# Softmax scores of a windowed-attention kernel: inverse roots, scaling and maximum moved between engines, and the issue order rewritten

## Chip, cores, metric

One Trainium2 chip, all 8 NeuronCores, one launch. The metric is the device time in microseconds (us) of the slowest core, as the median of the runs. Each core has five engines with their own instruction streams, which meet only through semaphores: PE (TensorE), ACT (ScalarE), DVE (VectorE), POOL (GpSimd) and SP (SyncE, here only a queue of DMAs).

## What is computed

Input x is (4, 1024, 128). A first stage is a one-head causal attention of width 128 with residual and layer norm. A second stage runs 6 layers, each an attention layer and a feed-forward layer with residuals; a last layer norm ends it. Cut to what matters here:

```python
def attn_layer(x, Wqkv, qs, ksc, Wo):           # 16 heads of 64
    q, k, v = split(x @ Wqkv)
    q = l2norm(q) * qs;  k = l2norm(k) * ksc    # t / max(norm(t), 1e-12), per token and head
    q = rotary(q); k = rotary(k)                # q*cos*scale + rotate_half(q)*sin*scale
    sim = q @ k.T * 8.0                         # window of 32 tokens and the 32 before it
    attn = softmax(where(mask, -max, sim))
    return (attn @ v) @ Wo
def ffn_layer(x, g, b, W1, b1, W2, b2):
    h = layernorm(x) * g + b;  a, gate = split(h @ W1 + b1)
    return a * gelu(gate) @ W2 + b2
```

## The kernel before

Each core takes 640 tokens of one batch (its own, with some recomputed ahead of them, so that no core needs another): 5 tiles of 128 tokens a layer, 30 tiles (T = 0 to 29) in the 6 layers. Everything after the first stage is one software pipeline, written out by hand: each engine's stream is a loop over steps s, and in it each piece of work is called for the tile (or feed-forward chunk) that is so many steps behind s. Only the differences between such offsets and the order within one step mean anything; an engine goes through its list strictly in order and waits at the semaphore of each piece.

The way of a tile: ACT `fetch` rounds x into a high part and DVE `fetch` makes the low part (L1016, L1017). PE `project_k`, `project_q` (L619 to L621, three products each) fill PSUM banks 2, 3 and 0, 1. ACT `square_k`, `square_q` (L845, L850) square them, DVE `sum_k`, `sum_q` (L1068, L1073) sum 64 columns a head, `floor_k`, `floor_q` (L1077, L1081) clamp. POOL `norm_k`, `norm_q` (L472, L477) raise the 16 sums to the power -0.5. DVE `rotate_k`, `rotate_q` (L1036, L1040) multiply the projections in PSUM by the rotary tables into two buffers, POOL `add_k`, `add_q` (L481, L485) add them. k is multiplied by its inverse norm on DVE (`scale_k`, L1086), q isn't: its inverse norm goes into the exponential as a scale. PE `turn_q`, `turn_k` transpose in halves of 4 blocks (L598), ACT copies them out (L828, L868), PE `scores` (L659) makes two halves in banks 4 and 5, on top of a mask product (L655). DVE `top` (L1092) takes the maximum of 64 columns a head from PSUM, `bias` (L1100) multiplies it by minus the inverse norm, and ACT `exps` (L894) runs one exponential for each head, as scale and bias differ by head: 16 a tile.

```python
for n in range(HALF * j, HALF * (j + 1)):
    e = nc.scalar.activation(prob[:, n * DH:(n + 1) * DH], banks(4, 2)[:, n * DH:(n + 1) * DH], ACT.Exp,
                             bias=nb[:, T % 2, n:n + 1], scale=rn[:, T % 2, 0, n:n + 1])
```

Then DVE `total` (L1111) and `inverse`, PE `turn_p`, ACT `copy_p`, PE `weigh` (L671) with the values that 16 DMAs a tile have laid out, DVE `share` (L1122), PE `turn_o`, ACT `copy_o`, PE `outputs` (L680), DVE `add_x` (L1127).

The feed-forward runs on chunks of 2, 2 and 1 tiles (256, 256 and 128 columns), begun at steps 4, 6 and 8 of a layer, so that three of five steps carry one: DVE `shift`, PE `mean`, DVE `centre`, POOL `squares` (L490), PE `variance`, DVE `add_eps`, POOL `deviation` (L496), DVE `diagonal`, PE `spread` (L701), DVE `normed`, ACT `gain`, DVE `low_part` (L1164), PE `up` in three pieces (L714 to L716), ACT `gates` (Gelu, L913), DVE `hidden` (L1169), PE `down` (L725), DVE `add_y` (L1176). The next layer's weights are loaded by SP and ACT, rounded on ACT (L332) and split on POOL (L339). PSUM banks 6 and 7 are a ring for everything transposed and for the values: each use waits until the copy of the use before in its bank is done (`take_ring`). Bank 4 is shared by mean, variance and spread with the scores, banks 2, 3 and 0 by `up` and `down` with the projections.

`rest_of_first` is the end of the first stage; in the loops before, it stands a few pieces into the first tiles (POOL at s = -1, PE and DVE at s = 1).

Of the kernel before, what the change touches and what calls it, by code (L numbers as in the profile page):

```python
# [44 lines left out]
QK_SCALE = 8.0  # L45
SLOTS = 2
# [10 lines left out]
def build(nc, t):  # L57
    ctx = ExitStack()
    with ctx:
# [55 lines left out]
        mx = sb("mx", [P, 2, HEADS])  # L115
        nb = sb("nb", [P, 2, HEADS])
# [78 lines left out]
        STEPS = range(-3, ALL + 9)  # L195
# [182 lines left out]
        with nc.Block() as block:  # L378
# [50 lines left out]
            def _(pool):  # L429
# [73 lines left out]

                for s in STEPS:
                    at_weights(s - 4, split_weights, W1_PIECE)
                    at_tile(s - 3, norm_q)
                    if s == -1:
                        rest_of_first()
                    at_weights(s - 3, split_weights, Q_PIECE)
                    at_weights(s - 2, split_weights, V_PIECE)  # L510
                    at_chunk(s - 5, last_deviation)
                    at_weights(s - 3, split_weights, K_PIECE)
                    at_tile(s - 2, add_k)
                    at_tile(s - 2, add_q)
                    at_tile(s - 2, norm_k)
                    at_chunk(s - 1, squares)
                    at_chunk(s - 1, deviation)

            @block.tensor
            def _(pe):  # L520
# [126 lines left out]
                def scores(T, j):  # L647
# [14 lines left out]
                    mm.then_inc(s_done, 1)  # L662

# [76 lines left out]
                for s in STEPS:  # L740
                    at_chunk(s - 3, last_turn)
                    at_tile(s - 1, project_q, 1)
                    if s == 1:
                        rest_of_first()
                    at_tile(s - 3, weigh)
                    at_tile(s - 2, turn_q, 1)
                    at_chunk(s - 1, up, 0)
                    at_chunk(s - 1, up, 1)
                    at_tile(s - 3, turn_o, 0)
                    at_tile(s - 2, scores, 0)  # L750
                    at_tile(s - 3, turn_o, 1)
# [585 lines left out]
```

## Time and profile before

| | us |
|---|---|
| median of 3 runs | 683.07 |
| lowest and highest of them | 682.84, 687.04 |
| span of the profiled execution, slowest core (core 6) | 680.5 |
| spans of the 8 cores | 678.2 to 680.5 |
| mean granted TensorE clock of the dies | 0.959, 0.960 |

The profile is of one execution. Its span runs from the first to the last instruction of the core; that execution has no other time of its own, and the median of the runs is 2.6 us above the span. Busy times are sums over the core; PE's records overlap each other, since matmuls are pipelined, so PE's issue is read from the starts of neighbouring rows.

### The profile page before, as it was taken

The numbers are of one execution on the slowest core, as the hardware profiler recorded it, in microseconds if no ns is written. First come the engines' busy times: TensorE is split into PE (matmuls) and PEld (weight loads), VectorE is DVE, ScalarE is ACT, GpSimd is POOL, SyncE is SP. The second block draws the span as 40 slices with busy tenths as digits, with TensorE's granted clock in tenths as the row PEclk, the third lists the DMA queues.
The fourth block names the chain that finished last, engine by engine and source line by source line (L and its number), as shares of the span: only waits on it lengthen the run. The fifth ranks groups of instructions, "written<-read, shape, count | busy, mean of one in ns | idle before, by whom it ended". The sixth has DMA issues, their size and how long they took to land.

```text
span 680.5 us, 18068 instructions; the slowest of 8 cores (678.2 to 680.5 us)
## 1 busy us (share of the span) xinstructions
PE 573.6 (84%) x6585; PEld 463.4 (68%) x6615; DVE 562.1 (83%) x932; ACT 521.1 (77%) x1115; POOL 421.2 (62%) x204
## 2 busy tenths in 40 slices
PE   5776788989889979889789888899888889889784
PEld 2554667767677757677667677777677777677673
DVE  0867788989988989998989898988898988989443
ACT  3534878979879979889979789979788879788731
POOL 7637676676676675766665776766675765656201
PEclk9987799989989999999999999999899999999975
DMA  8222323253432242433243333253323222222200
GB/s 222 77 78 67 97 73 87 63 106 79 114 94 66 60 112 73 114 95 73 67 111 87 95 87 75 79 113 98 81 74 75 63 56 71 59 59 53 63 1 19
DMA packets 34592, 55.10 MB, mean 81 GB/s; under 512 B 9806, under 2 KB 14156, under 8 KB 34508
## 3 DMA queue, kind: packets, MB, share of 16 engines
q1 hardware_dynamic: 31258, 50.45, 29.6%
q10 hardware_dynamic: 3250, 3.52, 1.8%
q8 instruction: 54, 0.88, 0.6%
q14 instruction: 30, 0.25, 0.1%
HBM read 22.14 MB, written 0.33 MB: 33 GB/s over the span
## 4 chain that ended last, share of the span: by engine, by line
PE 41%; DVE 29%; issue 14%; POOL 7%; ACT 2%; DVEq 1%; POOLq 0%; ACTq 0%
PE ps L598 9%; PE ps L671 8%; DVE t L1040 6%; PE ps L619 4%; POOL rn L472 4%; DVE t L1036 4%; DVE mx L1092 4%; PE ps L621 4%; PE ps L620 4%; DVE nb L1100 3%; DVE ss L1068 3%; PE ps L680 3%; DVE gl L1169 3%; POOL sqc L490 2%; PE ps L725 2%
## 5 line engine op out<-in xcount | busy, mean ns | idle before, releaser
L894 ACT ACTIVATE prob<-ps,nb,rn 128x64 f32<-128x64 f32 x480 | 149.5, 430 | 24.1 <-DVE nb L1100 23.4
L472 POOL TENSOR_TENSOR rn<-ss,half 128x16 f32<-128x16 f32 x30 | 87.3, 2909 | 87.5 <-DVE ss L1077 87.4
L477 POOL TENSOR_TENSOR rn<-ss,half 128x16 f32<-128x16 f32 x30 | 87.2, 2906 | 21.3 <-DVE ss L1081 21.3
L485 POOL TENSOR_TENSOR t<-t 128x1024 f32<-128x1024 f32 x30 | 71.2, 2373 | 31.6 <-DVE t L1040 31.5
L598 PE MATMUL ps<-ident,t 128*128 128x128 f32 x480 | 72.9, 280 | 18.6 <-ACT vsb L874 15.6
L481 POOL TENSOR_TENSOR t<-t 128x1024 f32<-128x1024 f32 x30 | 74.0, 2466 | 23.2 <-DVE t L1040 23.2
L1036 DVE TENSOR_TENSOR t<-ps,rot 128x1024 f32<-128x1024 f32 x60 | 73.2, 1219 | 17.0 <-ACT sq L845 10.6
L598 PEld LDWEIGHTS ps<-ident,t 128*128 128x128 f32 x480 | 55.1, 142 | 38.7 <-issue 28.8
L1040 DVE TENSOR_TENSOR t<-ps,rot 128x512 f32<-128x512 f32 x120 | 76.7, 680 | 0.0
L868 ACT COPY kpad<-ps 64x512 f32<-64x512 f32 x120 | 69.2, 577 | 2.6 <-PE ps L598 1.1
L659 PE MATMUL ps<-kpad,qT 128*32 128x128 f32 x1920 | 66.6, 281 | 4.4
L619 PE MATMUL ps<-wqk_lo,xs_hi 128*128 128x512 f32 x120 | 57.6, 480 | 6.0 <-DVE xs_lo L1017 6.0
L659 PEld LDWEIGHTS ps<-kpad,qT 128*32 128x32 f32 x1920 | 50.0, 111 | 18.2 <-issue 18.1
L680 PEld LDWEIGHTS ps<-oT,wo 128*128 128x128 f32 x480 | 59.7, 196 | 2.8 <-issue 0.2
L671 PE MATMUL ps<-vbd,pT 128*32 128x128 f32 x1920 | 60.1, 278 | 0.3 <-DVE ysh L1159 0.3
L680 PE MATMUL ps<-oT,wo 128*128 128x128 f32 x480 | 60.1, 280 | 0.0
L671 PEld LDWEIGHTS ps<-vbd,pT 128*32 128x32 f32 x1920 | 52.1, 112 | 11.1 <-issue 11.1
L1100 DVE SCALAR_TENSOR_TENSOR nb<-mx,rn 128x8 f32<-128x8 f32 x60 | 53.8, 896 | 5.9
L828 ACT COPY pT<-ps 128x512 f32<-128x512 f32 x60 | 34.5, 600 | 29.7 <-PE ps L598 29.5
L598 PE MATMUL ps<-ident,on 128*128 128x128 f32 x240 | 39.3, 288 | 18.6 <-DVE on L1122 18.6
L828 ACT COPY oT<-ps 128x512 f32<-128x512 f32 x60 | 35.1, 585 | 20.0 <-PE ps L598 19.4
L621 PE MATMUL ps<-wqk_hi,xs_hi 128*128 128x512 f32 x120 | 50.2, 418 | 0.0
(130 smaller groups left out, 1422.1 us busy)
## 6 DMA issues: line engine op xcount, KB each, us to landing
vbd<-vsb SPq DMA_DIRECT2D x480, 64.0 KB, 2.0
raw<-in_wqkv SPq DMA_DIRECT2D x18, 512.0 KB, 4.0
rot<-in_rot SPq DMA_DIRECT2D x6, 640.0 KB, 4.8
wo<-in_wo ACTq DMA_DIRECT2D x5, 512.0 KB, 4.2
raw<-in_w SPq DMA_DIRECT2D x6, 341.0 KB, 3.3
qk_sc<-in_qk_sc SPq DMA_DIRECT2D x6, 128.0 KB, 6.1
w<-in_w ACTq DMA_DIRECT2D x5, 128.0 KB
t<-in_xT SPq DMA_DIRECT2D x1, 512.0 KB, 3.6
```

The source lines that it names most:

```text
L472: nc.gpsimd.tensor_tensor(rn[:, T % 2, 1, :], ss[:, T % 2, 1, :], half[:, :], ALU.pow).then_inc(k_norm, 1)
L477: nc.gpsimd.tensor_tensor(rn[:, T % 2, 0, :], ss[:, T % 2, 0, :], half[:, :], ALU.pow).then_inc(q_norm, 1)
L598: mm = nc.tensor.transpose(ps[:, bank, m * P:(m + 1) * P], src[:, o:o + P], ident[:, :])
L619: nc.tensor.matmul(ps[:, bank, :], xs_hi[:, T % 2, :], lo, start=True, stop=False)
L621: return nc.tensor.matmul(ps[:, bank, :], xs_hi[:, T % 2, :], hi, start=False, stop=True)
L659: mm = nc.tensor.matmul(ps[w * WIN:(w + 1) * WIN, 4 + j, (m % 4) * P:(m % 4 + 1) * P], qT[:, T % 2, m, w * WIN:(w + 1) * WIN], kpad[:, m, ...
L671: mm = nc.tensor.matmul(ps[w * WIN:(w + 1) * WIN, 4 + m // 4, (m % 4) * P:(m % 4 + 1) * P], pT[:, m, w * WIN:(w + 1) * WIN], vbd[:, T % 2, ...
L680: mm = nc.tensor.matmul(ps[:, 1, 0:P], wo[:, m, :], oT[:, m, :], start=(m == 0), stop=(m == PAIRS - 1))
L894: e = nc.scalar.activation(prob[:, n * DH:(n + 1) * DH], banks(4, 2)[:, n * DH:(n + 1) * DH], ACT.Exp, bias=nb[:, T % 2, n:n + 1], scale=r ...
L1036: nc.vector.tensor_tensor(by_head(t1[:, g, :]), src, cos, ALU.mult).then_inc(done, 1)
L1040: nc.vector.tensor_tensor(by_head(t2[:, g, :])[:, :, e:e + DH // 2], src[:, :, DH // 2 - e:DH - e], sin, ALU.mult).then_inc(done, 1)
L1100: nc.vector.scalar_tensor_tensor(out=nb[:, T % 2, heads], in0=mx[:, T % 2, heads], scalar=-1.0, in1=rn[:, T % 2, 0, heads], op0=ALU.mult, ...
```

## The change

Five edits and a new order:

1. POOL's two `pow` instructions a tile (`norm_k`, `norm_q`) go. DVE makes one guess for q and k together from the bits of the sums (`guess`, 128x32, after one joint `floor` in place of two), and POOL refines it in 3 Newton steps of 4 instructions (`norms`, 128x32 each), every one of which waits for the one before by the semaphore `stepped`.
2. q is multiplied by its inverse norm on POOL (`scale_q`, 128x1024), and `turn_q` waits for that.
3. `bias` goes; `top` writes the negated maximum as rounded fp32, and PE adds it to the scores in PSUM with one product of a rounded identity and the maxima, each repeated over 64 columns (`lower`, 128x512, twice a tile).
4. `exps` is one exponential of 512 columns a half, without scale and bias: 2 a tile.
5. The order of all four compute engines' loops is rewritten, and `rest_of_first` now stands ahead of every tile's pieces. SP's list is as before.

The diff, cut: declarations and semaphores are mostly left out, and of the four loops the new order alone is shown (the old ones are printed above).

```diff
+identr = sb("identr", [P, P], F32R)
+nmax = sb("nmax", [P, 2, HEADS], F32R)
+nt = sb("nt", [P, 2 * HEADS])
...
-    def norm_k(T):
-        pool.wait_ge(k_low, T + 1)
-        after(pool, k_ready, T - 1)
-        nc.gpsimd.tensor_tensor(rn[:, T % 2, 1, :], ss[:, T % 2, 1, :], half[:, :], ALU.pow).then_inc(k_norm, 1)
-
-    def norm_q(T):
-        pool.wait_ge(q_low, T + 1)
-        after(pool, exp_done, 2 * (T - 1))
-        nc.gpsimd.tensor_tensor(rn[:, T % 2, 0, :], ss[:, T % 2, 0, :], half[:, :], ALU.pow).then_inc(q_norm, 1)
+    def norms(T):
+
+        x, y = both(ss, T), both(rn, T)
+        pool.wait_ge(guessed, T + 1)
+        for i in range(NEWTON):
+            after(pool, stepped, NEWTON_OPS * T + 4 * i)
+            nc.gpsimd.tensor_tensor(nt[:, :], y, y, ALU.mult).then_inc(stepped, 1)
+            pool.wait_ge(stepped, NEWTON_OPS * T + 4 * i + 1)
+            nc.gpsimd.tensor_tensor(nt[:, :], nt[:, :], x, ALU.mult).then_inc(stepped, 1)
+            pool.wait_ge(stepped, NEWTON_OPS * T + 4 * i + 2)
+            nc.gpsimd.tensor_scalar(nt[:, :], nt[:, :], -0.5, 1.5, ALU.mult, ALU.add).then_inc(stepped, 1)
+            pool.wait_ge(stepped, NEWTON_OPS * T + 4 * i + 3)
+            nc.gpsimd.tensor_tensor(y, y, nt[:, :], ALU.mult).then_inc(stepped, 1)
...
+    def scale_q(T):
+        pool.wait_ge(q_added, T + 1)
+        pool.wait_ge(stepped, NEWTON_OPS * (T + 1))
+        nc.gpsimd.tensor_tensor(by_head(t1[:, 0, :]), by_head(t1[:, 0, :]), per_head(rn[:, T % 2, 0, :]), ALU.mult).then_inc(q_ready, 1)
...
     for s in STEPS:
+        at_tile(s - 20, add_k)
+        at_tile(s - 20, add_q)
+        at_tile(s - 20, norms)
+        at_chunk(s - 19, squares)
+        at_tile(s - 20, scale_q)
+        at_weights(s - 21, split_weights, W1_PIECE)
+        if s == -3:
             rest_of_first()
+        at_chunk(s - 19, deviation)
+        at_weights(s - 19, split_weights, V_PIECE)
+        at_chunk(s - 26, last_deviation)
+        at_weights(s - 19, split_weights, K_PIECE)
+        at_weights(s - 21, split_weights, Q_PIECE)
...
     def turn_q(T, j):
-        pe.wait_ge(q_added, T + 1)
+        pe.wait_ge(q_ready, T + 1)
         turn("q", T, j, t1[:, 0, :])
...
+    def lower(T, j):
+
+        if T == 0:
+            pe.wait_ge(identr_ready, 1)
+        pe.wait_ge(top_ready[j], T + 1)
+        top = nmax[:, T % 2, HALF * j:HALF * (j + 1)]
+        nc.tensor.matmul(ps[:, 4 + j, :], identr[:, :], per_head(top, HALF), start=False, stop=True,
+                         skip_group_check=True).then_inc(lowered, 1)
...
     for s in STEPS:
+        at_chunk(s - 19, last_turn)
+        at_chunk(s - 16, down)
+        at_tile(s - 17, lower, 1)
+        at_tile(s - 16, values, 0)
+        if s == -3:
             rest_of_first()
+        at_chunk(s - 15, mean)
+        at_tile(s - 16, values, 1)
+        at_tile(s - 15, project_k)
+        at_tile(s - 17, turn_p, 0)
+        at_chunk(s - 15, variance)
+        at_tile(s - 15, project_q, 0)
+        at_tile(s - 16, turn_q, 0)
+        at_tile(s - 17, turn_p, 1)
+        at_tile(s - 16, turn_k, 0)
+        at_chunk(s - 15, spread)
+        at_tile(s - 16, turn_k, 1)
+        at_tile(s - 15, project_q, 1)
+        at_tile(s - 17, weigh)
+        at_tile(s - 16, turn_q, 1)
+        at_chunk(s - 15, up, 0)
+        at_chunk(s - 15, up, 1)
+        at_tile(s - 16, scores, 0)
+        at_tile(s - 17, turn_o, 0)
+        at_tile(s - 17, turn_o, 1)
+        at_tile(s - 16, scores, 1)
+        at_tile(s - 16, lower, 0)
+        at_chunk(s - 15, up, 2)
+        at_tile(s - 17, outputs)
...
-        act.wait_ge(nb_ready[j], T + 1)
+        act.wait_ge(lowered, 2 * T + j + 1)
         act.wait_ge(s1_pv, TILES)
-        for n in range(HALF * j, HALF * (j + 1)):
-            e = nc.scalar.activation(prob[:, n * DH:(n + 1) * DH], banks(4, 2)[:, n * DH:(n + 1) * DH], ACT.Exp,
-                                     bias=nb[:, T % 2, n:n + 1], scale=rn[:, T % 2, 0, n:n + 1])
-        e.then_inc(exp_done, 1)
+        nc.scalar.activation(prob[:, j * 512:(j + 1) * 512], ps[:, 4 + j, :], ACT.Exp).then_inc(exp_done, 1)
...
     for s in STEPS:
+        at_tile(s - 8, copy_k, 1)
+        at_tile(s - 7, carry_k)
+        at_tile(s - 8, copy_q, 1)
+        at_weights(s - 6, round_weights, K_PIECE)
+        at_chunk(s - 7, gates, 0)
+        at_tile(s - 9, copy_o, 0)
+        at_tile(s - 6, fetch_one_of, 1)
+        at_tile(s - 9, copy_o, 1)
+        at_chunk(s - 7, gates, 1)
+        at_chunk(s - 7, gates, 2)
+        at_tile(s - 8, exps, 0)
+        at_tile(s - 6, fetch_one_of, 2)
+        at_tile(s - 6, fetch_one_of, 4)
+        at_weights(s - 8, round_weights, W1_PIECE)
+        at_tile(s - 6, fetch_one_of, 0)
+        at_weights(s - 7, round_weights, Q_PIECE)
+        at_tile(s - 8, exps, 1)
+        at_tile(s - 7, copy_v, 0)
+        at_tile(s - 5, fetch_one_of, 3)
+        at_chunk(s - 7, next_ff)
+        at_tile(s - 9, next_wo)
         if s == -3:
             rest_of_first()
+        at_tile(s - 6, square_k)
+        at_tile(s - 8, copy_p, 0)
+        at_tile(s - 7, copy_q, 0)
+        at_tile(s - 8, copy_p, 1)
+        at_weights(s - 6, round_weights, V_PIECE)
+        at_tile(s - 7, copy_k, 0)
+        at_chunk(s - 6, gain)
+        at_tile(s - 6, square_q)
...
-    def floor_k(T):
+    def floor(T):
         dve.wait_ge(k_summed, T + 1)
-        nc.vector.tensor_scalar_max(ss[:, T % 2, 1, :], ss[:, T % 2, 1, :], 1e-24).then_inc(k_low, 1)
-
-    def floor_q(T):
         dve.wait_ge(q_summed, T + 1)
-        nc.vector.tensor_scalar_max(ss[:, T % 2, 0, :], ss[:, T % 2, 0, :], 1e-24).then_inc(q_low, 1)
+        nc.vector.tensor_scalar_max(both(ss, T), both(ss, T), 1e-24).then_inc(low, 1)
+
+    def guess(T):
+
+        dve.wait_ge(low, T + 1)
+        after(dve, q_ready, T - 1)
+        after(dve, k_ready, T - 1)
+        nc.vector.tensor_scalar(both(rn, T).bitcast(I32), both(ss, T).bitcast(I32), -0.5, RSQRT_GUESS,
+                                ALU.mult, ALU.add).then_inc(guessed, 1)
 
     def scale_k(T):
         dve.wait_ge(k_added, T + 1)
-        dve.wait_ge(k_norm, T + 1)
+        dve.wait_ge(stepped, NEWTON_OPS * (T + 1))
         nc.vector.tensor_tensor(by_head(t1[:, 1, :]), by_head(t1[:, 1, :]), per_head(rn[:, T % 2, 1, :]), ALU.mult).then_inc(k_ready, 1)
 
     def top(T, h):
 
         dve.wait_ge(s_done, 2 * T + h + 1)
-        after(dve, nb_ready[h], T - 1)
-        nc.vector.tensor_reduce(mx[:, T % 2, HALF * h:HALF * (h + 1)], by_head(ps[:, 4 + h, :]), AX.X, ALU.max).then_inc(mx_ready[h], 1)
-
-    def bias(T, h):
-
-        dve.wait_ge(q_norm, T + 1)
-        after(dve, exp_done, 2 * (T - 1))
-        dve.wait_ge(mx_ready[h], T + 1)
-        heads = slice(HALF * h, HALF * (h + 1))
-        nc.vector.scalar_tensor_tensor(out=nb[:, T % 2, heads], in0=mx[:, T % 2, heads], scalar=-1.0, in1=rn[:, T % 2, 0, heads],
-                                       op0=ALU.mult, op1=ALU.mult).then_inc(nb_ready[h], 1)
+        nc.vector.tensor_reduce(nmax[:, T % 2, HALF * h:HALF * (h + 1)], by_head(ps[:, 4 + h, :]), AX.X, ALU.max,
+                                negate=True).then_inc(top_ready[h], 1)
...
     for s in STEPS:
+        at_tile(s - 16, add_x)
+        at_chunk(s - 14, add_y)
+        at_tile(s - 13, fetch_one_of, 1)
+        at_tile(s - 13, fetch_one_of, 2)
+        at_chunk(s - 13, shift)
+        at_tile(s - 13, fetch_one_of, 4)
+        at_tile(s - 13, fetch_one_of, 0)
+        at_chunk(s - 32, last_normed)
+        at_chunk(s - 13, centre)
+        at_tile(s - 15, total)
+        at_tile(s - 13, next_rot)
+        at_tile(s - 15, inverse)
+        at_chunk(s - 17, last_sum)
+        at_tile(s - 14, copy_v, 1)
+        at_chunk(s - 13, add_eps)
+        at_tile(s - 14, scale_k)
+        at_tile(s - 12, fetch_one_of, 3)
+        at_chunk(s - 13, diagonal)
+        at_tile(s - 13, sum_k)
+        at_chunk(s - 13, normed)
+        at_tile(s - 13, rotate_k0)
+        at_tile(s - 13, rotate_k1)
+        at_chunk(s - 13, low_part)
+        at_tile(s - 15, share)
+        at_tile(s - 13, rotate_q0)
+        at_tile(s - 13, rotate_q1)
+        if s == -3:
             rest_of_first()
+        at_chunk(s - 13, hidden, 0)
+        at_tile(s - 14, top, 0)
+        at_tile(s - 13, sum_q)
+        at_tile(s - 13, floor)
+        at_tile(s - 13, guess)
+        at_chunk(s - 13, hidden, 1)
+        at_chunk(s - 13, hidden, 2)
+        at_tile(s - 14, top, 1)
```

`both(ap, T)` is the 32 columns of a tile's k and q sums side by side, `RSQRT_GUESS` is 0x5F3759DF as a number, `per_head` repeats each head's value over its 64 columns.

## Rows read from the trace of the kernel before

**Rows 1.** Windows view, 280 to 380 us: PE, PEld, DVE, ACT, POOL busy; clock, DMA, GB/s.

```profile
280.00:380.00 100.00, 87.31 (x1079) 71.28 (x1084) 90.44 (x145) 85.64 (x184) 67.48 (x31) 1.00 0.35 89
```

**Rows 2.** DVE's timeline, 300 to 420 us: start, length, instruction, idle before it.

```profile
307.73 0.29 DVE L1127 TENSOR_TENSOR yT<-ps,xT 128x128 f32<-128x128 f32 x1 [0.27 <-PE ps L680]
...
329.72 0.29 DVE L1127 TENSOR_TENSOR yT<-ps,xT 128x128 f32<-128x128 f32 x1 [0.71 <-PE ps L680]
...
348.06 0.28 DVE L1127 TENSOR_TENSOR yT<-ps,xT 128x128 f32<-128x128 f32 x1
...
370.04 0.29 DVE L1127 TENSOR_TENSOR yT<-ps,xT 128x128 f32<-128x128 f32 x1 [0.72 <-PE ps L680]
...
387.70 0.28 DVE L1127 TENSOR_TENSOR yT<-ps,xT 128x128 f32<-128x128 f32 x1
...
407.45 0.29 DVE L1127 TENSOR_TENSOR yT<-ps,xT 128x128 f32<-128x128 f32 x1 [0.27 <-PE ps L680]
```

**Rows 3.** PE's timeline, 300 to 400 us.

```profile
305.75 1.95 PE L680 MATMUL ps<-oT,wo 128*128 128x128 f32 x16
...
325.67 1.53 PE L725 MATMUL ps<-gl,w 128*128 128x256 f32 x6 [1.27 <-DVE gl L1169]
...
327.74 1.95 PE L680 MATMUL ps<-oT,wo 128*128 128x128 f32 x16
...
368.06 1.95 PE L680 MATMUL ps<-oT,wo 128*128 128x128 f32 x16
...
379.16 0.66 PE L598 MATMUL ps<-ident,on 128*128 128x128 f32 x4 [0.93 <-DVE on L1122]
...
383.59 1.95 PE L680 MATMUL ps<-oT,wo 128*128 128x128 f32 x16
```

**Rows 4.** Costliest groups of the page: count, busy us, mean ns, idle before and releaser.

```profile
L894 ACT ACTIVATE prob<-ps,nb,rn 128x64 f32<-128x64 f32 x480 | 149.5, 430 | 24.1 <-DVE nb L1100 23.4
L472 POOL TENSOR_TENSOR rn<-ss,half 128x16 f32<-128x16 f32 x30 | 87.3, 2909 | 87.5 <-DVE ss L1077 87.4
...
L1100 DVE SCALAR_TENSOR_TENSOR nb<-mx,rn 128x8 f32<-128x8 f32 x60 | 53.8, 896 | 5.9
L828 ACT COPY pT<-ps 128x512 f32<-128x512 f32 x60 | 34.5, 600 | 29.7 <-PE ps L598 29.5
```

**Rows 5.** POOL's timeline, start of the layers and middle.

```profile
50.56 2.34 POOL L485 TENSOR_TENSOR t<-t 128x1024 f32<-128x1024 f32 x1
...
321.99 2.38 POOL L485 TENSOR_TENSOR t<-t 128x1024 f32<-128x1024 f32 x1 [1.29 <-DVE t L1040]
```

**Rows 6.** DVE's timeline at the same two moments.

```profile
51.38 1.55 DVE L1077 TENSOR_SCALAR ss<-ss 128x16 f32<-128x16 f32 x1
...
322.76 1.63 DVE L1100 SCALAR_TENSOR_TENSOR nb<-mx,rn 128x8 f32<-128x8 f32 x1
```

**Rows 7.** POOL's timeline: two lone short products, of 128 and of 256 columns.

```profile
389.62 0.40 POOL L490 TENSOR_TENSOR sqc<-xc 128x128 f32<-128x128 f32 x1
...
644.79 0.62 POOL L490 TENSOR_TENSOR sqc<-xc 128x256 f32<-128x256 f32 x1 [9.73 <-DVE xc L1140]
```

**Rows 8.** Chain of waits, 333 to 345 us: start, length, what.

```profile
333.87 0.87 PE ps L598 x8
334.74 0.23 PE ps L619
...
335.44 1.93 PE ps L671 x64
...
340.03 1.21 DVE t L1036
341.24 1.19 DVE t L1040 x2
342.44 0.61 DVE mx L1092
...
344.84 1.21 DVE ss L1068
```

More of the change, by code:

```diff
@@ L20 @@
 F32R = mybir.dt.float32r
+I32 = mybir.dt.int32
 ALU = mybir.AluOpType
@@ L45 @@
 QK_SCALE = 8.0
+RSQRT_GUESS = float(0x5F3759DF)
 SLOTS = 2
@@ L193, in build @@
         PIECE_STEP = {K_PIECE: -4, Q_PIECE: -3, W1_PIECE: -2, V_PIECE: 0}
-        STEPS = range(-3, ALL + 9)
+        STEPS = range(-3, ALL + 36)
         def tile_at(s, behind):
@@ L249, in by_tile, with both @@
             return ap.rearrange("p (i c) -> p i c", i=TILES)
+        def both(ap, T):
+            return ap[:, T % 2, :, :].rearrange("p g h -> p (g h)")
         def per_head(ap, n=HEADS):
@@ L740, in _ @@
                 for s in STEPS:
-                    at_chunk(s - 3, last_turn)
-                    at_tile(s - 1, project_q, 1)
-                    if s == 1:
-                        rest_of_first()
[L745 to L751, printed above, removed]
@@ L752, in _ @@
-                    at_chunk(s - 1, up, 2)
-                    at_tile(s - 2, scores, 1)
-                    at_chunk(s - 1, down)
-                    at_tile(s - 1, values, 0)
-                    at_tile(s - 3, outputs)
-                    at_tile(s - 1, values, 1)
-                    at_tile(s - 1, turn_q, 0)
-                    at_chunk(s, mean)
-                    at_tile(s, project_k)
-                    at_tile(s - 2, turn_p, 0)
-                    at_chunk(s, variance)
-                    at_tile(s - 2, turn_p, 1)
@@ L764, in _ @@
-                    at_tile(s, project_q, 0)
-                    at_tile(s - 1, turn_k, 0)
-                    at_chunk(s, spread)
-                    at_tile(s - 1, turn_k, 1)
+                    at_chunk(s - 19, last_turn)
[3 more added lines that the diff above has]
+                    if s == -3:
+                        rest_of_first()
+                    at_chunk(s - 15, mean)
+                    at_tile(s - 16, values, 1)
@@ L792, in _ @@
                 nc.scalar.copy(vnat[:, :, :].rearrange("p k c -> p (k c)"), banks(6, 2)).then_inc(s1_v, 1)
+                nc.scalar.copy(identr[:, :], ident[:, :]).then_inc(identr_ready, 1)
                 round_up(act, 0, K_PIECE)
@@ L1066, in sum_k @@
                     dve.wait_ge(k_squared, T + 1)
-                    after(dve, k_norm, T - 1)
+                    after(dve, stepped, NEWTON_OPS * (T - 1))
                     nc.vector.tensor_reduce(ss[:, T % 2, 1, :], by_head(sq[:, 1, :]), AX.X, ALU.add).then_inc(k_summed, 1)
@@ L1217, in _ @@
-                    at_chunk(s - 1, normed)
-                    at_tile(s - 1, rotate_k0)
-                    at_tile(s - 1, rotate_k1)
-                    at_tile(s - 3, inverse)
-                    at_chunk(s - 1, low_part)
-                    at_tile(s - 3, share)
-                    if s == 1:
-                        rest_of_first()
-                    at_chunk(s - 3, last_sum)
-                    at_tile(s - 1, rotate_q0)
-                    at_tile(s - 1, rotate_q1)
-                    at_tile(s - 2, top, 0)
@@ L1229, in _ @@
-                    at_tile(s - 2, bias, 0)
-                    at_chunk(s - 1, hidden, 0)
-                    at_chunk(s - 1, hidden, 1)
-                    at_chunk(s - 1, hidden, 2)
-                    at_tile(s, fetch_one_of, 3)
-                    at_tile(s - 1, sum_k)
-                    at_tile(s - 2, top, 1)
-                    at_chunk(s - 1, add_y)
-                    at_tile(s - 2, bias, 1)
-                    at_tile(s - 1, floor_k)
-                    at_tile(s - 1, sum_q)
@@ L1240, in _ @@
-                    at_tile(s - 3, add_x)
-                    at_tile(s, fetch_one_of, 0)
-                    at_chunk(s, shift)
-                    at_tile(s, fetch_one_of, 1)
-                    at_tile(s, fetch_one_of, 2)
+                    at_tile(s - 16, add_x)
[4 more added lines that the diff above has]
+                    at_tile(s - 13, fetch_one_of, 4)
```

69 lines of the change are left out of this document (9 added, 60 removed).

## Prediction

> **What bounds the kernel now.** I read the windows first. In steady work DVE is busy 90.4 us of 100, PE 87.3, ACT 85.6, POOL 67.5, at a full clock [rows 1]. No engine is full, two are near it. Then DVE's timeline, for the length of the five steps of a layer, from one `add_x` to the next [rows 2]: 22.0, 18.3, 22.0, 17.7 and 19.7 us, together 99.7. The two long ones carry a chunk of 256 columns, the last one that of 128, the other two none. So six layers are 598 of the 680.5 us, and what a change is worth is what it takes from these three kinds of step.
>
> PE's timeline gives PE's own work in a step without a chunk, from `outputs` to `outputs`: 15.53 us less a wait of 0.93, 14.6 [rows 3]. Five of these are 73. PE's busy time is 87.0 in 99.7 us by rows 1, so the chunks add 14 a layer, some 5.6 for one of 256 columns and 2.8 for that of 128. A long step took 21.99 with one wait of 1.27 for `hidden` in it [rows 3]: it is close to PE's work of 20.2. A plain step is 3 us above it: there the turn from engine to engine sets the time, and DVE's queue above all.
>
> A stall in that queue is the third thing to see. `bias` works on 8 columns and takes 896 ns in the mean [rows 4]: 1.63 us at 322.76 [rows 6], and it ends as POOL's `add_q` (321.99 for 2.38) ends [rows 5]. One `floor_k` (16 columns, started at 51.38) took 1.55 us [rows 6], and ended as `add_q` of 50.56 ended at 52.90. So a DVE instruction that works from SBUF to SBUF can be held until POOL's product is through. The Trainium skill (GPSIMD Engine Reference, 8. Key points) says that GpSimd shares its SBUF interfaces with VectorE and collides with DVE instructions that have two SBUF inputs or run in a 2-port mode. `floor`, `guess` and `scale_k` are of these kinds, so the rule speaks against this change in two places, both priced below from the rows.
>
> **The change, part by part, for a tile.**
>
> ACT. 16 exponentials of 64 columns, 5.0 us of busy time a tile (149.5 / 30, rows 4), become 2 of 512. A copy of 512 columns from PSUM takes 0.60 [rows 4]; I take that: 1.2 us, so 3.8 less. ACT falls from 85 to some 66 us of 100 and cannot bound; beyond this it only makes the probabilities ready about 3.8 us earlier for a given maximum.
>
> DVE. Two `bias` go, 1.8 us (2 x 0.896). Two `floor` become one and a `guess` comes: nothing, if not held. But both now stand right behind `top` and `sum_q` (0.61 + 1.21, rows 8), and `add_q` starts with the end of `rotate_q` and lasts 2.4: `floor` is held for some 0.6 us, the stall of `bias` come back at a third. Net 1.2 less a tile.
>
> PE. Two `lower` of 512 columns. Products of that width stand 0.23 apart in a run [rows 8]; alone, behind another shape, more. Between 0.23 and 0.5 each I take 0.35: 0.7 more, 15.3 for a plain step. `lower` also makes a new turn from DVE to PE to ACT, which ACT's 3.8 us pay for.
>
> POOL. Two pows of 2.91 go [rows 4]. `scale_q` comes, as wide as `add_q`: 2.4 (if the repeated operand is no dearer). Then 12 small instructions, each waiting for the last. Nothing like them is in the trace. The lone product of 128 columns takes 0.40, that of 256 0.62 [rows 7]; on that line one of 32 columns is 0.24, and with a twentieth of a us for the semaphore (an estimate) about 0.29. From below, 12 at DVE's 0.17 a step are 2.0 us; from above, 12 at 0.40 with 0.08 are 5.8. I take 3.5, by the line. In sum POOL's busy time stays: -5.8 + 2.4 + 3.5.
>
> The order. What decides is that q's path is now one chain through POOL, once around for each tile. From the end of `rotate_q` of one tile to that of the next:
>
> - `add_q` 2.4; then `floor` and `guess`, which it held, 0.45; the 12 steps 3.5; `scale_q` with its semaphore 2.5: 8.85
> - PE, in its new order: `turn_q` half 0, `turn_p` half 1, both `turn_k`, 16 blocks at 0.87 for 8 [rows 8], 1.75, with 0.4 for the PSUM ring; `project_q` half 1 is 3 products, 0.7; `weigh` 1.93 + 0.1 [rows 8]: 4.9
> - DVE: `share` 1.2 and a semaphore, 1.3, then `rotate_q` 1.21 + 1.19 [rows 8]: 3.7
>
> together 17.45. To this comes the second collision. `scale_q` on POOL and `scale_k` on DVE both wait for the last of the 12 steps, and hold each other. If DVE goes first, `scale_q` starts 1.15 later; if POOL does, DVE is held 2.4, but that is off the loop, save some 0.4. By the same row durations DVE reaches `scale_k` within 0.5 us of the last step, so it can fall either way: I add 0.45. A plain step becomes 17.9, against 18.3 and 17.7 before: nothing gained. A step with 128 columns has `squares` (0.4), `normed` and `low_part` on the same chain: 18.7, from 19.7. In a long step that chain takes about 19.4, under PE's work of 15.3 + 5.6 = 20.9; with 0.1 for waits 21.0, from 22.0.
>
> A layer: 2 x 21.0 + 18.7 + 2 x 17.9 = 96.5, from 99.7: -3.2, and six times that -19.2. At the start `rest_of_first` now precedes everything. Before, tile 0's `add_q` came soon after it, at 50.56 [rows 5], as k was rotated ahead of it; now k's rotation (2.4) follows it, and then the Newton chain in place of a pow, 0.6 longer: 3 us later. The shorter exponentials give back some 2 of them at once (1.9 a half). +1. The tail keeps its chain (feed-forward of the last chunk): the last normalizations come later in the list but beside other work, 0. Weight splits on POOL (2.4 each) stand behind `scale_q` and before the next `add_k`, where the loop leaves 4 us: 0, and 2.4 a piece if that cover went.
>
> 680.5 - 19.2 + 1 = 662.3 for the span, and with the 2.6 us between span and median 664.9. I say 664.
>
> If DVE's `floor` were not held, the loop would be 0.4 shorter and the sum 7 us lower. By the skill's rule it is held, and the row at 51.38 agrees.
>
> **Rivals.**
>
> A: the chain through POOL hides. If the small steps cost about 0.2 each, or start-to-start less than their length, the loop falls to 16 us or less and PE bounds every step: 5 x 15.3 + 14 + 2 of waits = 92.5 a layer, -7.2, in all 641. For it: memory of 32 columns is little, and DVE's 16-column instruction takes 0.17. Against: POOL's shortest product in rows 7 is 0.40. The same time would come about if PE's queue has slack at places where I have charged the ring.
>
> B: slower. The 12 serial steps cost 4.5 (0.375 each) and DVE's `scale_k` wins the tie each time. A plain step is then 17.45 + 1 + 1.15 = 19.6, one of 128 columns 20.3, a long one 21.5: 102.5 a layer, +2.8, and 680.5 + 17 + 1 + 2.6 = 701. It decides from a layer of 99.7: at 3.9 us for the 12 steps with DVE first, at 5.1 with POOL first. For it: two waits put into the one loop that is already at the length of the plain steps. Against: short rows lie on the line to 0.24.
>
> C: hardly a change. Everything as forecast, but DVE wins each tie: plain 18.6, 128 columns 19.2, long 21.0, 98.4 a layer, -7.8 in all, 677. This is the case in which the change doesn't do what it says: work leaves ACT, which did not bound, and what `bias` gave back is spent on `floor` and `scale_k`.
>
> **How the numbers follow.** The forecast has 0.46, A 0.24, C 0.14, B 0.16. About 1% (7 us) is what a measurement of this kernel can tell from no change: under 676 is faster, over 690 slower. The forecast and A give almost all of faster, with part of C: 0.71. C and the upper end of the forecast give 0.13 for within 1%, B with a little of C 0.16 for slower. The range reaches down past A's 641, as the lower end of the small steps allows, to 636, and up into B to 694, where its decisive point is passed but not its full price.
>
> **What would show it.** In the profile after: DVE's `add_x` rows at 21.0, 17.9 and 18.7 apart in place of those of rows 2. POOL's 12 small rows 0.25 to 0.33 from start to start, 3.5 in all. `floor` at 0.7 in the mean and ending with `add_q`; `scale_k` or `scale_q` longer than 1.2 or 2.4 by the other. PE waiting before `turn_q` half 0 for `scale_q` in plain steps only; ACT some 110 us less busy. Wrong: plain steps at PE's 15 to 16 us (then A), small steps over 0.36 apart (then B), or long steps that stay at 22, by a wait for `low_part` or `hidden` that I priced too low.

## The result, and the profile after

The changed kernel takes 729.27 us (median), the kernel before 684.64 in the same comparison: ratio 1.066, interval 1.062 to 1.070. Slower by 6.6%, where 664 was forecast. The steps of a layer, again on DVE's timeline, from `add_x` (now L1149) to `add_x`; beside [rows 2]:

```profile
330.20 0.29 DVE L1149 TENSOR_TENSOR yT<-ps,xT 128x128 f32<-128x128 f32 x1 [0.43 <-PE ps L706]
...
355.76 0.29 DVE L1149 TENSOR_TENSOR yT<-ps,xT 128x128 f32<-128x128 f32 x1
...
376.81 0.29 DVE L1149 TENSOR_TENSOR yT<-ps,xT 128x128 f32<-128x128 f32 x1 [0.43 <-PE ps L706]
...
400.22 0.29 DVE L1149 TENSOR_TENSOR yT<-ps,xT 128x128 f32<-128x128 f32 x1
...
420.04 0.29 DVE L1149 TENSOR_TENSOR yT<-ps,xT 128x128 f32<-128x128 f32 x1 [0.33 <-PE ps L706]
```

25.6, 21.1, 23.4 and 19.8 us, and 18.7 for the step with 128 columns (another layer: 25.9, 22.4, 21.9, 19.7, 18.7). The last is the forecast to the tenth. The steps with 256 columns are up to 5 us longer than the forecast's 21.0, the plain ones 2 to 5 longer than 17.9. The windows view of the changed kernel, 280 to 380 us, stands beside [rows 1], with the same columns:

```profile
280.00:380.00 100.00, 87.79 (x1060) 70.60 (x1059) 86.09 (x129) 64.49 (x106) 56.74 (x82) 0.98 0.33 84
```

In these 100 us ACT is 21 us lighter, POOL 11, DVE 4, PE as before, and the clock is 0.98. But a layer now lasts 108.6 us and not 99.7, so a share of 100 us says little of the work. Over the whole span ACT's busy time fell from 521.1 to 419.4 us and POOL's from 421.2 to 397.0, while PE's rose from 573.6 to 606.2 (the rows of `lower` are 29.9 us; 30 of 60 mask products, some 12 us, have no row in the trace of before). DVE's went from 562.1 to 566.2, although two `bias` a tile are gone: an instruction that is held counts as busy, so held time stands in these sums as work. The chain of waits names the place: `diagonal` (L1173), 3% of the whole, was no item before. Three timelines and a windows view of the changed kernel show what happens around it. On POOL's, the deviation (pow) and the split of the next layer's K weights:

```profile
337.72 1.62 POOL L513 TENSOR_TENSOR rstd<-var,half 128x2 f32<-128x2 f32 x1 [2.19 <-DVE var L1167]
339.30 2.34 POOL L347 TENSOR_TENSOR wqk_lo<-raw,wqk_hi 128x1024 fp32r<-128x1024 f32 x1
```

On DVE's, `scale_k` and `diagonal`, which has both inputs in SBUF and 256 columns:

```profile
337.56 1.21 DVE L1117 TENSOR_TENSOR t<-t,rn 128x1024 f32<-128x1024 f32 x1
339.37 2.56 DVE L1173 TENSOR_TENSOR sqc<-ident,rstd 128x256 f32<-128x256 f32 x1 [0.60 <-POOL rstd L513]
```

On PE's, `spread` (L727), which waits for it, and the `weigh` behind:

```profile
341.98 0.71 PE L727 MATMUL ps<-sqc,ones 128*128 128x128 f32 x4 [2.18 <-DVE sqc L1173]
...
343.98 3.32 PE L697 MATMUL ps<-vbd,pT 128*32 128x128 f32 x64
```

The deviation ends at 339.34, and both engines start at once: POOL the split, DVE the diagonal. The split ends at 341.64, the diagonal at 341.93 after 2.56 us in place of 0.43. PE stood for 2.2 us, and its next `weigh` (L697, 64 products) takes 3.32 us, not the 1.9 of [rows 8]. The windows view of the changed kernel, over PE's wait and what follows, has the reason; its last columns are granted clock, DMA share and GB/s:

```profile
343.40:347.30 3.90, 3.90 (x67) 2.91 (x66) 2.68 (x4) 3.70 (x6) 1.47 (x1) 0.56 0.71 204
347.30:349.00 1.70, 1.70 (x15) 1.70 (x16) 1.57 (x2) 0.97 (x3) 1.01 (x1) 1.00 0.33 83
```

Soon behind its wait PE was granted 0.56 of 2.4 GHz for 3.9 us, the lower level of 1.2 nearly all the time, and then full speed again. The 2.2 us of the stall bring 1.4 us more on this `weigh`.

That is not so each time. The diagonal was held nine times on this core, and the clock fell behind five of them. Here is one of the others, with its stall as long and the `weigh` inside the window (452.33, 1.96 us):

```profile
450.56 0.71 PE L727 MATMUL ps<-sqc,ones 128*128 128x128 f32 x4 [2.17 <-DVE sqc L1173]
...
450.50:455.00 4.50, 4.44 (x81) 3.76 (x82) 4.50 (x8) 2.91 (x5) 0.59 (x1) 1.00 0.61 177
```

The steps show what a fall costs. The first step of a layer with 256 columns is 24.1 us where the clock stayed and 24.7 to 25.9 where it fell, the second 21.9 and 23.4, the plain step between them 21.1 and 22.4 to 22.8. Nine falls in these steps come to some 13 us by these differences (an estimate), of the 45 that were lost. Over the middle of the run the granted clock was 0.99 in the kernel before; the windows view has, for the changed kernel and for the last repaired one (number 9 below):

```profile
110.00:620.00 510.00, 441.04 (x5081) 356.01 (x5079) 432.12 (x630) 319.95 (x528) 298.75 (x406) 0.96 0.30 78
...
110.00:620.00 510.00, 480.65 (x5782) 390.01 (x5784) 435.04 (x710) 360.57 (x595) 336.00 (x455) 1.00 0.33 85
```

The deviation itself took 1.62 us, where 0.70 would do: DVE's `scale_k` (337.56 to 338.77) held it. POOL is held by DVE as DVE by POOL.

The second place is the low part of x, in the plain step behind. POOL's timeline of the changed kernel there, with `scale_q` and the split of W1:

```profile
357.69 1.90 POOL L502 TENSOR_TENSOR t<-t,rn 128x1024 f32<-128x1024 f32 x1
359.55 1.67 POOL L347 TENSOR_TENSOR w_lo<-raw,w_hi 128x682 fp32r<-128x682 f32 x1
```

And DVE's, with the two low parts:

```profile
358.24 1.50 DVE L1042 TENSOR_TENSOR xs_lo<-xT,xs_hi 64x128 fp32r<-64x128 f32 x1 [0.69 <-ACT xs_hi L848]
359.76 1.60 DVE L1043 TENSOR_TENSOR xs_lo<-xT,xs_hi 64x128 fp32r<-64x128 f32 x1
```

`scale_q` (L502) runs to 359.59, the split of W1 to 361.22. The two low parts, 0.28 us each when alone, end at 359.74 and 361.36, one behind each. `project_k` waits for them, and starts 2.8 us late, as PE's timeline has it:

```profile
361.42 0.50 PE L636 MATMUL ps<-wqk_lo,xs_hi 128*128 128x512 f32 x1 [2.78 <-DVE xs_lo L1043]
```

What the forecast had priced is there as well. From the groups by line and shape of the changed kernel: count, then busy us, mean ns, idle before and releaser:

```profile
L502 POOL TENSOR_TENSOR t<-t,rn 128x1024 f32<-128x1024 f32 x30 | 60.4, 2013 | 2.0
...
L1117 DVE TENSOR_TENSOR t<-t,rn 128x1024 f32<-128x1024 f32 x30 | 43.1, 1437 | 2.7 <-POOL rn L489 2.7
...
L489 POOL TENSOR_TENSOR rn<-rn,nt 128x32 f32<-128x32 f32 x90 | 22.7, 253 | 7.5
...
L353 DVE TENSOR_TENSOR rot<-rot,qk_sc 128x1280 f32<-128x1280 f32 x6 | 16.2, 2704 | 0.0
...
L1104 DVE TENSOR_SCALAR ss<-ss 128x32 f32<-128x32 f32 x30 | 13.8, 461 | 3.2
```

A Newton step's instructions take 219 to 253 ns, 12 of them from 310.69 to 314.48: 3.8 us by start and end, 3.5 in the forecast. `scale_q` is 1.9 when alone, 2.4 in the forecast. `floor` is held to 0.46 in the mean (0.7). `scale_k` is 1.44 in the mean and 1.22 when alone, but it was 1.43 in the kernel before as well. The rotary table's scaling (L353) is held too: 2.70 us in the mean, 1.75 in the kernel before, 1.48 when alone.

### The profile page after: what moved, and what is told of

The parts are those of the page before. It is cut to its first block, busy times and chain, and to the rows that moved or that the text cites. A ratio compares the mean times of both kernels' runs of the same rounds, so it can differ in the third digit from the quotient of the medians.

```text
span 727.6 us, 18016 instructions; the slowest of 8 cores (724.2 to 727.6 us)
## 1 busy us (share of the span) xinstructions
PE 606.2 (83%) x6675; PEld 485.0 (67%) x6675; DVE 566.2 (78%) x872; ACT 419.4 (58%) x696; POOL 397.0 (55%) x534
## 4 chain that ended last, share of the span: by engine, by line
PE 53%; DVE 20%; issue 11%; POOL 10%; ACT 3%; DMA 1%; DVEq 0%; SPq 0%; ACTq 0%; POOLq 0%
PE ps L615 12%; PE ps L697 7%; PE ps L676 5%; PE ps L706 5%; POOL t L502 3%; DVE sqc L1173 3%; PE ps L636 3%; DVE t L1066 3%; PE ps L638 3%; PE ps L637 3%; PE ps L751 3%; DVE t L1062 2%; POOL rstd L513 2%; DVE ss L1099 2%; PE ps L740 2%
## 5 line engine op out<-in xcount | busy, mean ns | idle before, releaser
L615 PE MATMUL ps<-ident,t 128*128 128x128 f32 x480 | 80.3, 296 | 25.1 <-ACT qT L857 8.8
L615 PEld LDWEIGHTS ps<-ident,t 128*128 128x128 f32 x480 | 57.6, 150 | 47.7 <-issue 25.9
L874 ACT ACTIVATE sq<-ps 128x1024 f32<-128x1024 f32 x30 | 30.8, 1025 | 77.1 <-PE ps L638 77.1
L697 PE MATMUL ps<-vbd,pT 128*32 128x128 f32 x1920 | 63.9, 289 | 0.7 <-DVE ysh L1181 0.7
L697 PEld LDWEIGHTS ps<-vbd,pT 128*32 128x32 f32 x1920 | 55.2, 117 | 13.5 <-issue 13.0
L502 POOL TENSOR_TENSOR t<-t,rn 128x1024 f32<-128x1024 f32 x30 | 60.4, 2013 | 2.0
L857 ACT COPY qT<-ps 128x512 f32<-128x512 f32 x60 | 35.2, 587 | 39.7 <-PE ps L615 38.5
L706 PEld LDWEIGHTS ps<-oT,wo 128*128 128x128 f32 x480 | 56.6, 192 | 1.8 <-issue 0.9
L922 ACT ACTIVATE prob<-ps 128x512 f32<-128x512 f32 x60 | 35.9, 598 | 30.2 <-PE ps L687 29.6
L637 PE MATMUL ps<-wqk_hi,xs_lo 128*128 128x512 f32 x120 | 51.0, 425 | 0.0
L636 PEld LDWEIGHTS ps<-wqk_lo,xs_hi 128*128 128x128 f32 x120 | 24.9, 207 | 37.3 <-DVE xs_lo L1043 34.8
```

What stands on the lines that cost most here:

```text
L502: nc.gpsimd.tensor_tensor(by_head(t1[:, 0, :]), by_head(t1[:, 0, :]), per_head(rn[:, T % 2, 0, :]), ALU.mult).then_inc(q_ready, 1)
L615: mm = nc.tensor.transpose(ps[:, bank, m * P:(m + 1) * P], src[:, o:o + P], ident[:, :])
L636: nc.tensor.matmul(ps[:, bank, :], xs_hi[:, T % 2, :], lo, start=True, stop=False)
L637: nc.tensor.matmul(ps[:, bank, :], xs_lo[:, T % 2, :], hi, start=False, stop=False)
L697: mm = nc.tensor.matmul(ps[w * WIN:(w + 1) * WIN, 4 + m // 4, (m % 4) * P:(m % 4 + 1) * P], pT[:, m, w * WIN:(w + 1) * WIN], vbd[:, T % 2, ...
L706: mm = nc.tensor.matmul(ps[:, 1, 0:P], wo[:, m, :], oT[:, m, :], start=(m == 0), stop=(m == PAIRS - 1))
```

## Experiments

Theory H: the loss is where the new order sets an SBUF product of POOL against one of DVE on the path. Rival L: it is the length of the serial chain on POOL. Each ratio is to the kernel before on the same chip. The runs were made on several chips, on which the kernel before took 682.5 to 684.6 us, so a difference of two runs' times is good to about 2 us.

**1. The diagonal goes first.** On the changed kernel:

```diff
+                def split_behind(s, k):
+                    f = feed_forward_at(s)
+                    if layer_beside(s if k == K_PIECE else s - 2, k) is not None and f is not None:
+                        pool.wait_ge(diag_ready, f + 1)
...
+                    split_behind(s - 19, K_PIECE)
                     at_weights(s - 19, split_weights, K_PIECE)
+                    split_behind(s - 19, Q_PIECE)
                     at_weights(s - 21, split_weights, Q_PIECE)
```

> The changed kernel, with one wait more: in the two steps of a layer in which a chunk of 256 columns and a weight split (K or Q, 2.34 us on POOL) fall together, POOL's split waits until DVE's diagonal is done. Theory H (the loss lies where the new order puts an SBUF product of POOL against one of DVE): diagonal falls from 2.56 to 0.43 us in those 10 steps, PE no longer idles 2 us before spread and no longer runs weigh at 3.3 in place of 1.95 us; 3.5 us for each of 10 steps, so 35 us less, about 694 (ratio to the kernel before 1.01 to 1.03). Rival L (the loss is the length of the serial chain on POOL, Newton steps and the scaling of q): the chain is as long as it was, and the time stays within 5 us of 729 (ratio 1.06).

708.17 us, ratio 1.037: 21 us back by a wait in two places of a layer. The diagonal as a group of this run:

```profile
L1181 DVE TENSOR_TENSOR sqc<-ident,rstd 128x256 f32<-128x256 f32 x12 | 5.1, 425 | 7.4 <-POOL rstd L519 7.4
```

Two `weigh` on PE's timeline of this run:

```profile
331.57 1.95 PE L705 MATMUL ps<-vbd,pT 128*32 128x128 f32 x64
...
374.09 1.96 PE L705 MATMUL ps<-vbd,pT 128*32 128x128 f32 x64
```

0.43 us and 1.95 us: both as expected. Of the 35 us that H gave, 21 came. The first step with 256 columns fell by some 4 us (25.9 to 22.0), the second by 2 (21.9 to 19.8), and the plain step between them rose by about 1 (22.4 to 23.6): there the low part's hold-up stood next in line. L alone is out.

**2. The low part before W1's split as well.**

```diff
+                def split_w1(l, k):
+                    pool.wait_ge(xs_ready, 2 * (l * TILES) + 2)
+                    split(pool, l, k)
...
-                    at_weights(s - 21, split_weights, W1_PIECE)
+                    at_weights(s - 21, split_w1, W1_PIECE)
```

> As the run with the diagonal first, and POOL's split of W1 (1.66 us, behind the scaling of q) also waits until DVE has made the low part of the next layer's first tile. Theory H: the second low-part product, 1.60 us in that step, falls to 0.29, five times, 6 to 7 us below the run with the diagonal first. Rival L: the same time as that run.

692.88 us, ratio 1.015: 15 us in five places, twice what was expected. The step lengths say where: one plain step of each layer falls from 22.4 to 23.8 us to 19.8. The second low part, 508 ns in the mean in the changed kernel, is in this run:

```profile
L1055 DVE TENSOR_TENSOR xs_lo<-xT,xs_hi 64x128 fp32r<-64x128 f32 x30 | 10.3, 344 | 0.9
```

The clock accounts for much of the rest: in run 1 PE stood 2.9 to 3.1 us for the low part in these five steps, and the clock fell to its lower level behind each of them; in this run it stood 1.5 us, and the clock fell behind none.

**3. The scaling of q on DVE**, `scale_q` in front of `scale_k` in DVE's loop, on the changed kernel.

```diff
-                    at_tile(s - 20, scale_q)
...
+                    at_tile(s - 14, scale_q)
                     at_tile(s - 14, scale_k)
```

> The changed kernel with the scaling of q moved from POOL to DVE, right ahead of the scaling of k. DVE gets 1.2 us a tile more, POOL 1.9 less. Theory H: the low part of x (held up to 1.4 us by POOL's scaling of q in the steps without a next chunk) and the scaling of k (2.2 in place of 1.2) are free, and deviation on POOL comes at once; DVE has idle time for the 1.2, so 10 to 20 us less, 710 to 719, with the diagonal still held by the splits. Rival L: the chain loses 0.6 a tile, 18 us less as well, but evenly over all steps. Rival D (DVE's queue bounds): 36 us more.

708.32 us, ratio 1.038: 21 us less. D is out; H and L both had about this. By the steps it isn't even: plain ones 19.7 and 18.8 (from 22.4 and 19.7), 128 columns 18.8 (18.7). Of those with 256 columns, the first fell to between 23.1 and 24.6 and the second rose from 21.9 to 23.8 in most layers. A chain shorter by the same amount for each tile doesn't give that; H's pattern is in the plain steps, and why the second long one rose was not looked into.

**4. Two Newton steps.** `NEWTON = 2`.

> The changed kernel with 2 Newton steps in place of 3 (the inverse roots are then less exact): the serial chain is 1.28 us shorter for each tile. Rival L: all of it comes back in each of 30 tiles, 38 us less, 691. Theory H: only the plain steps have this chain on the path that sets the end, and the chunk steps partly, 10 to 20 us less, 709 to 719.

703.48 us, ratio 1.031: 26 us less, between the two. Again the plain step, in which the low part had been held, gave 2.5 and that with 128 columns 0.7; some 6 us came at the first three tiles. A shorter chain also ends before DVE's low part comes, so this run doesn't tell the two apart; number 12 does.

**5. Numbers 1 to 3 together.**

> The run with the diagonal and the low part first (692.9 us), and the scaling of q on DVE ahead of the scaling of k. Theory H (what is left of the loss is the low part of x held by POOL's scaling of q, 1.2 to 1.6 us in the two plain steps of a layer, and a chain 0.6 us longer through POOL): plain steps fall from 19.8 to 18.5 and the time to about 680. Rival D (with the splits out of the way DVE bounds, at 1.2 us a tile more): 700 or more.

681.00 us, ratio 0.997. As H expected; the plain steps are 18.9 and 18.8.

**6. The scaling of q yields to the low part of the next tile**, on number 2:

```diff
                     pool.wait_ge(stepped, NEWTON_OPS * (T + 1))
+                    if T + 1 < ALL:
+                        pool.wait_ge(xs_ready, 2 * (T + 1) + 2)
```

> The run with the diagonal and the low part first, and POOL's scaling of q also waits until DVE has made the low part of the next tile. Theory H: in the two plain steps of a layer the low part takes 0.3 and 0.3 us in place of 1.5 to 1.9 in one of them, project_k starts 1.2 to 1.6 earlier, the scaling of q some 0.6 later: 0.6 to 1.2 us for each of 12 steps, 679 to 686. Rival: what decides the plain steps is the scaling of q itself, on its way to turn_q; then its delay costs as much as the low part gains, 690 to 696.

676.44 us, ratio 0.990, interval 0.988 to 0.992: 16 us less, more than H's 7 to 14, and now below the kernel before. The groups of this run: the two low parts, of all 30 tiles, and the scaling of the rotary table (L353):

```profile
L353 DVE TENSOR_TENSOR rot<-rot,qk_sc 128x1280 f32<-128x1280 f32 x6 | 16.2, 2703 | 0.0
...
L1056 DVE TENSOR_TENSOR xs_lo<-xT,xs_hi 64x128 fp32r<-64x128 f32 x30 | 10.1, 337 | 7.6 <-ACT xs_hi L862 7.4
...
L1057 DVE TENSOR_TENSOR xs_lo<-xT,xs_hi 64x128 fp32r<-64x128 f32 x30 | 8.7, 289 | 0.9
```

Plain steps are 18.5 and 18.4, that with 128 columns 18.7, one with 256 columns 19.8 and the other 21.4 to 23.2. The rival, that the delay of `scale_q` costs what the low part gains, is out.

**7. `scale_k` behind the diagonal**, on number 2: the line `at_tile(s - 14, scale_k)` moves behind `diagonal` in DVE's loop.

> The run with the diagonal and the low part first, and DVE scales k behind the diagonal in place of ahead of it. Theory H: POOL's pow for the deviation, 1.6 us beside the scaling of k, falls to 0.7, and in chunk steps the diagonal comes 0.9 earlier; 17 chunk steps, of which part is on the path: 5 to 12 us less, 681 to 688. Rival: k's transposes then wait for the scaling of k, which is 1 us later, and the time stays at 693 or rises.

707.09 us, ratio 1.034: 14 us more, the rival's way. The hold-ups went as H had said: the deviation takes 0.71 us in the mean in place of 1.55, `scale_k` 1.22 in place of 1.40. But DVE now idles 19 us in all in front of the diagonal (10 in number 2), with the longer `scale_k` still to come, and in one step of a layer PE waits 1.2 to 1.3 us for `scale_k`. So a hold-up taken away is not yet time won. To free a short instruction by moving a long one back was the wrong trade.

**8. The new arithmetic in the old order**, with the moves that its dependences ask for (told in the expectation).

> The new arithmetic (Newton steps, scaling of q on POOL, maximum subtracted on PE, 2 exponentials) in the loops of the kernel before, with the fewest moves that it needs: turn_q half 0 goes behind project_q half 0, lower stands behind scores half 1 and behind outputs, floor and guess behind sum_q, the scaling of k behind total. Theory H (the order carries the loss): 665 to 690, near the kernel before or below it. Rival L (the arithmetic carries it, by its chain through POOL): 710 to 730, near the changed kernel.

806.12 us, ratio 1.179. This expectation missed by far, and H falls in the form "the order carries the loss". PE's largest group of this run says why:

```profile
L615 PE MATMUL ps<-ident,t 128*128 128x128 f32 x480 | 93.6, 334 | 96.8 <-DVE t L1117 50.9 <-POOL t L502 41.8 <-ACT qT L857 3.4
```

97 us of PE's idle time is in front of the transposes, 51 of it for `scale_k`, 42 for `scale_q`. The old lists, with these moves, leave no room for a chain of 3.8 + 1.9 us between the sums and the transposes. The new order does. It is good for this arithmetic, but for some few meetings in it. (Another arrangement near the old one wasn't tried.)

**9. The rotary table moved**, on number 6: made for the next layer at a layer's third tile, behind `sum_k`.

```diff
-                    if i == TILES - 1 and l + 1 < LAYERS:
+                    if i == 2 and l + 1 < LAYERS:
...
                     at_tile(s - 13, sum_k)
+                    at_tile(s - 13, next_rot)
```

> The run with all three yields (676.4 us), and DVE's scaling of the next layer's rotary table (1.48 us alone, 2.85 where it stands, held by POOL's scaling of q) moved from the last tile of a layer to its third, between sum_k and rotate_k, where DVE waits 1.3 us for PE in any case. Theory H: the step of 21.9 to 23.2 us falls by 2 or more, five times, 664 to 668. Rival: that step is PE's, and the move gives less than 3 us.

667.77 us, ratio 0.978, interval 0.976 to 0.979. From the second layer on the long step is 19.9: a layer is 19.9 + 18.5 + 19.8 + 18.8 + 18.7 = 95.7 us, where the forecast had 96.5. The scaling of the table, 2.70 in the mean before, is now:

```profile
L353 DVE TENSOR_TENSOR rot<-rot,qk_sc 128x1280 f32<-128x1280 f32 x6 | 10.5, 1752 | 0.0
```

**10. The same kind of wait in the kernel before.**

```diff
                     pool.wait_ge(q_parts, 3 * T + 3)
+                    after(pool, nb_ready[0], T)
```

> The kernel before, with one wait: POOL's add_q of a tile starts only when DVE's bias of the tile before (half 0) is done. If hold-ups on the path of SBUF products are what the before kernel lost too, bias falls from 1.63 to 0.17 us, DVE is 1.5 us a tile less busy, add_q is 0.9 later under cover of turn_q's distance: 0.6 to 1.2 us a step less, 650 to 668. Rival: DVE's queue has the room, and add_q's delay reaches turn_q: 680 to 690.

667.11 us, ratio 0.977. `bias`, 896 ns in the mean in [rows 4], as one line's view has it:

```profile
L1101 DVE SCALAR_TENSOR_TENSOR nb<-mx,rn x60: 150/168/691, 65.6 to 625.4; 128x8 f32<-128x8 f32 x60
```

Its longest is now 0.69 us, in the kernel before 1.78; its median is as before. One wait in the old kernel gives as much as all of the change with its repairs.

**11. Without `lower`**, on number 6; the maximum is taken but not subtracted, and `exps` waits for it directly.

> The run with all three yields, without lower: the maximum is still taken but not subtracted, and the exponentials wait for it alone. It prices lower, which the prediction put at 0.7 us of PE a tile. If PE bounds the chunk steps, 0.6 to 0.7 us for each of 18 steps and little in the others, which the chain over POOL sets: 10 to 13 us less, 663 to 667. If the turn from DVE to PE to ACT is on the path as well, more than 20 less.

673.81 us, ratio 0.987: 2.6 us less. Neither side's size. A `lower` takes 0.3 to 0.4 us between its neighbours on PE, but in steps of 256 columns only 0.3 of 0.7 come back, in plain ones nothing to 0.2.

**12. Two Newton steps, on number 9.**

> The run with all yields and the rotary table moved (667.8 us), with 2 Newton steps in place of 3 (the inverse roots are then less exact). The serial chain is 1.28 us shorter a tile. If it is this chain that sets the steps without a 256-column chunk (18.4 to 18.8 us) and PE those with one (19.8), then the 18 former fall by up to 1.3 us and the 12 latter hardly: 12 to 23 us less, 645 to 656. If PE sets the former too, less than 5.

658.24 us, ratio 0.963: 9.5 less, below the 12 expected. The steps tell more: 128 columns 18.7 to 18.0, plain ones unchanged at 18.5 and 18.8, 256 columns unchanged; 6 us come at the first three tiles. So with the collisions gone the chain over POOL does not set the plain steps. POOL has the 1.28 us and spends it waiting for the low part, by the wait that number 6 put in. From the waits of this run between 100 and 600 us, in all, times, longest:

```profile
POOL t L514 <- DVE xs_lo L1057: 24.6, 10, 2.7
...
PE ps L686 <- DVE on L1158: 10.7, 11, 1.3
```

The first of these is 11.7 us in number 9: POOL waits 12.9 us longer in ten steps, just the 1.28 us each. And PE waits for DVE's `share` (L1158) in front of the scores. That loop, turned k to `rotate_k`, `share`, `rotate_q` and back over `scores`, was not taken apart further; that it sets the 18.5 is argued from these waits, not shown. Nor does this run say what the chain would set in a kernel without the wait of number 6.

## Why the prediction was wrong

What bounds the kernel: the reading of rows 1 to 4 held. The stall of `bias` was real: the wait of run 10, which takes most of it away, is worth 16 us of the kernel before.

ACT: 521.1 us of busy time became 419.4, 102 less, 114 forecast. DVE: `floor` held 0.3 us in the mean in place of 0.6. PE: `lower` was priced at 0.7 a tile, 21 us in all; in all it is worth 2.6 us (run 11). POOL: the 12 steps 3.8 (3.5), `scale_q` 1.9 (2.4), together right within 0.2.

The step that failed is the one on the weight splits: "Weight splits on POOL (2.4 each) stand behind `scale_q` and before the next `add_k`, where the loop leaves 4 us: 0". POOL had those 4 us, and that was all I asked. But a split also holds a DVE instruction that has both inputs in SBUF (2.56 us for 0.43), and the short one that meets it there is on the path: `diagonal` for K and Q (run 1: 21 us), the low part of x for W1 (run 2: 15 us). The collision was named in the prediction, with the rule of the Trainium skill and two rows, and then followed for `floor` and `scale_k` alone. The same omission, a second time: `scale_q` was held against `scale_k`, which hardly mattered, and not against the low part of the next tile (run 6: 16 us) nor the rotary table (run 9: 9 us). These four are 61.5 us, from 729.3 to 667.8 (60 by the ratios). None of them had a term above 0 in the sum.

That 667.8 lies 4 us from the forecast is in part luck, as its terms were off both ways. The steps with 256 columns are 19.8 and 19.9 in run 9, a full us below the 20.9 that the forecast took for PE's own work in them; the plain ones are 0.6 and 0.9 longer than 17.9. Together a layer is 0.8 us shorter than forecast. The ends took that back: the first `add_x` is 3.3 us later than in the kernel before (1 forecast), and from the last one to the end are 2.9 us more (0 forecast).

Part of the price was a second one: PE's lower clock behind some of these stalls, 1.4 us on the `weigh` shown and some 13 us in all by the estimate above. The forecast had no term for it. The repairs took stalls and falls away together, and no run parts the two.

The plain steps: 17.9 by the chain over POOL, in the end 18.5 and 18.8, but by run 12 not through that chain. The number came near for another reason than was given.

The tie between `scale_q` and `scale_k` was to arise for every tile, as DVE would reach `scale_k` within 0.5 us of the last small step. One line's view of each, with shortest, median and longest in ns, says otherwise:

```profile
L1117 DVE TENSOR_TENSOR t<-t,rn x30: 1207/1218/2203, 60.3 to 678.3; 128x1024 f32<-128x1024 f32 x30
...
L502 POOL TENSOR_TENSOR t<-t,rn x30: 1900/1902/3150, 60.4 to 676.0; 128x1024 f32<-128x1024 f32 x30
```

Both medians are those of an instruction alone. DVE came to `scale_k` 0.8 us after the start of `scale_q` in the step with 128 columns, where it was held to 2.2, and 1.8 to 6 us after it in the others, where at most its last tenth was left of `scale_q`; only the first four tiles differ, and `scale_q` was held in three of them and nowhere else. The 0.45 a tile was for a meeting of one step in five.

Rival B forecast a slower kernel and 701, by small steps that cost 0.375 and a lost tie. Slower came, but neither of its two causes: the small steps are 0.32 apart, and the tie is not what is paid.

The rule of the Trainium skill (GPSIMD Engine Reference, 8. Key points) was borne out in both directions: 2.56 for 0.43 on DVE, 1.62 for 0.70 on POOL. It bore on every SBUF product of both engines, and the forecast took it through two of them.

## To carry over

Where two engines hold each other's instructions, a long one off the path costs the short one on the path that it meets: when pieces are moved, list for each long POOL product which DVE instructions with SBUF operands can fall beside it, and price those. A wait that makes the long one yield is nearly free, and it was worth 16 us even in the kernel that had not been changed. A list that an engine "has time for" is not yet a list that costs nothing. And compare busy time for each unit of work, not for each 100 us, when the unit has changed its length.

## What the hardware showed

A DVE product of two SBUF inputs that starts at the same moment as a POOL product can lose: `diagonal` started 0.07 us after the split, and was held for all of its 2.34. POOL's `scale_q`, of 1024 columns with a repeated second operand, takes 1.90 us; its `add_q`, of 1024 columns with a full one, 2.37. After an idle stretch of 2.18 us PE was granted 0.56 of its clock for 3.9 us, and `weigh` took 3.3 in place of 1.95; after one of 2.17 us at 450.56 the clock stayed at 1.00 and `weigh` took 1.96. So the length of the stall before it does not by itself say whether the clock falls.
